# Layer 0's attention stream: a slot of four heads and one query block, scores in one set of banks

**Profiler page.** One profiled execution on the slowest core, in us unless ns is written; L12 is line 12 of the kernel. 1 busy time (PEld: TensorE's weight loads), 2 busy tenths in 40 slices (PEclk: granted clock), 3 DMA queues, 4 the chain that ended last, 5 costly groups with the idle time before them and its releaser, 6 DMA issues. The chain is left out here.

```text
span 833.9 us, 19324 instructions
## 1 busy us (share of the span) xinstructions
PE 745.6 (89%) x6352; PEld 468.1 (56%) x6352; DVE 607.5 (73%) x2058; ACT 463.0 (56%) x1485; POOL 425.5 (51%) x424
## 2 busy tenths in 40 slices
PE   6999889888869999899999999998985799999944
PEld 3766666666754444555555455786774655555523
DVE  2766787797786778899999997342347588888856
ACT  2477877674531000888988887100333578776734
POOL 4354655563003657566666666000730378888840
PEclk9999999999989999999999999999995599999976
DMA  9500000000003666400000000440468412222225
GB/s 321 205 2 2 2 2 1 2 2 2 1 0 91 170 169 168 124 2 1 2 2 1 2 2 1 163 165 26 123 249 206 131 56 76 77 75 77 75 71 186
DMA packets 32241, 63.24 MB, mean 76 GB/s; under 512 B 6592, under 2 KB 21068, under 8 KB 31280
## 3 DMA queue, kind: packets, MB, share of 16 engines
q1 hardware_dynamic: 20704, 41.40, 15.5%
q0 software_dynamic: 4896, 11.95, 4.6%
q10 hardware_dynamic: 6544, 8.67, 3.9%
HBM read 41.01 MB, written 9.84 MB: 61 GB/s over the span
## 5 line engine op out<-in xcount | busy, mean ns | idle before, releaser
L1430 ACT ACTIVATE a_room<-a_room,a_nm 128x257 f32<-128x257 f32 x256 | 127.3, 499 | 87.5 <-DVE a_nm L1267 87.5
L1471 POOL TENSOR_TENSOR a_room<-a_room,a_rd 128x1024 f32<-128x1024 f32 x64 | 121.2, 1893 | 52.7 <-DVE a_rd L1275 51.5
L1267 DVE CUSTOM_DVE_ANT_0 a_room<-a_ps,table,NSK 128x256 f32<-128x256 f32 x256 | 107.9, 478 | 0.4 <-PE a_ps L1125 0.4
L838 ACT ACTIVATE l_Pr<-l_Sm,l_nm 128x128 f32<-128x128 f32 (+1 forms) x192 | 88.3, 461 | 32.9 <-DVE l_nm L658 18.9
L924 POOL TENSOR_TENSOR l_Pr<-l_Pr,l_rd 128x256 f32<-128x256 f32 (+1 forms) x80 | 81.9, 1041 | 46.8 <-DVE l_rd L672 46.6
L1125 PEld LDWEIGHTS a_ps<-room 64*128 64x128 f32 x512 | 44.2, 186 | 53.9 <-DVE a_nm L1267 48.8
L1125 PE MATMUL a_ps<-room 64*128 64x256 f32 x512 | 72.3, 402 | 1.4 <-DVE a_nm L1267 1.4
L1247 DVE SCALAR_TENSOR_TENSOR a_room<-a_ps,BQK,table 128x512 f32<-128x512 f32 x80 | 56.4, 747 | 19.0 <-PE a_ps L1206 19.0
L1206 PE MATMUL a_ps<-a_room,W 128*128 128x512 f32 x160 | 69.7, 593 | 0.0
L1153 PE MATMUL a_psO<-a_room,room 128*64 128x512 f32 x256 | 68.8, 617 | 0.0
L1477 POOL TENSOR_TENSOR a_room<-a_room 128x512 f32<-128x512 f32 x20 | 25.4, 1269 | 72.8 <-DVE a_room L1247 72.8
(11 more groups left out here) (333 smaller groups left out, 1782.9 us busy)
## 6 DMA issues: line engine op xcount, KB each, us to landing
room<-a_room SPq DMA_DIRECT2D x96, 64.0 KB, 2.0
room<-a_room ACTq DMA_DIRECT2D x96, 64.0 KB, 2.1
room<-in_w_in SPq DMA_DIRECT2D x1, 6144.0 KB, 18.4
room<-in_c_in SPq DMA_DIRECT2D x1, 4096.0 KB, 14.3
room<-pairs SPq DMA_DIRECT2D x8, 512.0 KB, 7.2
W<-in_w SPq DMA_DIRECT2D x1, 3072.0 KB, 13.2
room<-in_w_out SPq DMA_DIRECT2D x1, 3072.0 KB, 21.0
W<-in_wo SPq DMA_DIRECT2D x1, 2048.0 KB, 9.5
```

What stands on the lines that cost most here:

```text
L838: nc.scalar.activation(Pr[:, t % 4, n, 0:n_keys], Sm[:, t % 2, n, 0:n_keys], ACT.Exp, bias=nm[:, t % 2, n:n + 1], scale=-1.0, accum_out=de ...
L1267: nc.vector.tensor_tensor_reduce(out=Sm[:, t % 2, n, 0:S], in0=psS(t)[:, n // 2, n % 2, :], in1=c["window"][:, n % 2, :], scale=-1.0, scal ...
L1430: nc.scalar.activation(Pr[:, t % 4, n, :], Sm[:, t % 2, n, :], ACT.Exp, bias=nm[:, t % 2, n:n + 1], scale=-1.0, accum_out=den[:, t % 2, n: ...
L1471: pool.tensor_tensor(p, p, rd[:, t % 2, :].unsqueeze(2).to_broadcast([P, 4, S]), ALU.mult).then_inc(normed, 1)
```

**Timings so far.**

| what | before |
|---|---|
| time, median of 3 runs | 836.75 us |
| profiled execution: its time, its span | 835.85 us, 833.9 us |
| TensorE busy | 745.6 us, 89% |
| VectorE busy | 607.5 us, 73% |
| ScalarE busy | 463.0 us, 56% |
| GpSimd busy | 425.5 us, 51% |
| mean granted clock of TensorE | 0.957 |

**Computes.**

```python
# self-attention of layer 0: B, S, D = 4, 256, 256; H = 16, dk = 16
scores = jnp.einsum('bhqd,bhkd->bhqk', Q, K) / dk ** 0.5
scores = jnp.where(causal, scores, -jnp.inf)
probs = jax.nn.softmax(scores, axis=-1)
attn = jnp.einsum('bhqk,bhkd->bhqd', probs, V)
x = _layernorm(x + attn.swapaxes(1, 2).reshape(B, S, D) @ Wo)
# cross-attention of layer 0: 8 heads, keys and values from ctx; x as (B, D, L)
qk = jnp.einsum('bhdq,bhdl->bhql', qh, kh) * scale
ret = jnp.einsum('bhql,bhdl->bhdq', jax.nn.softmax(qk, axis=-1), vh)
x = _layernorm(x + gamma * ret)
...
```

**Patch.** A slot becomes four heads with one of the two query blocks: the even slot of a group has query block 0 (in self-attention 128 keys), the odd one query block 1 (256 keys). Its four score products read four different groups of 32 rows and write one bank of `psS` each, always the same four. Score(t) therefore waits for the peaks of slot t-1, where it waited for those of slot t-2. LAG goes from 2 to 3. The copies out of `psT` take two heads each, and in cross-attention they write blocks of 128 with gaps between. GpSimd scales a self-attention slot in one operation instead of two.

```diff
@@
-    LAG = 2
+    LAG = 3
...
-    def width(self, t):
-        return 3 * P if self.kind(t) == "self" else 4 * P
-
-    def keys(self, t, qt):
-        return P if self.kind(t) == "self" and qt == 0 else S
+    def keys(self, t):
+        return P if self.kind(t) == "self" and t % 2 == 0 else S
...
-        def group_of(t):
-            return t // 2
+        def turned_pair(t, a):
+
+            n_keys, heads = plan.keys(t), PT[:, (t // 2) % 2, 2 * a:2 * a + 2]
+            made = psT[:, a, 0:2 * n_keys].rearrange("p (n k c) -> p n k c", n=2, c=P)
+            if plan.kind(t) == "self":
+                return heads[:, :, (t % 2) * P:(t % 2) * P + n_keys].rearrange("p n (k c) -> p n k c", c=P), made
+            return heads.rearrange("p n (k q c) -> p n k q c", k=2, q=2)[:, :, :, t % 2], made
 
         @block.tensor
         def _(pe):
             def score(t):
-                need(pe, s["maxed"], 4 * (t - 1))
+                need(pe, s["maxed"], 4 * t)
                 kind, b, g = plan.groups[t // 2]
                 if kind == "cross" and g == 0 and t % 2 == 0:
                     pe.wait_ge(s["self_x"], 2 * b + 2)
                     if b == 0:
                         pe.wait_ge(loads["ctx"], 16)
-                for qt in range(2):
-                    for u in range(2):
-                        n = 2 * (t % 2) + u
-                        rows = slice(n * 32, (n + 1) * 32)
-                        n_keys = plan.keys(t, qt)
-                        if kind == "self":
-                            q, k = QT[rows, 4 * b + g, qt * P:(qt + 1) * P], KT[rows, 4 * b + g, 0:n_keys]
-                        else:
-                            q, k = X[rows, 2 * b + g, qt * P:(qt + 1) * P], CTX[rows, 2 * b + g, :]
-                        last = nc.tensor.matmul(psS[:, 2 * (t % 2) + u, qt, 0:n_keys], q, k,
-                                                start=True, stop=True, skip_group_check=True)
+                qt, n_keys = t % 2, plan.keys(t)
+                for n in range(4):
+                    rows = slice(n * 32, (n + 1) * 32)
+                    if kind == "self":
+                        q, k = QT[rows, 4 * b + g, qt * P:(qt + 1) * P], KT[rows, 4 * b + g, 0:n_keys]
+                    else:
+                        q, k = X[rows, 2 * b + g, qt * P:(qt + 1) * P], CTX[rows, 2 * b + g, :]
+                    last = nc.tensor.matmul(psS[:, n, 0, 0:n_keys], q, k,
+                                            start=True, stop=True, skip_group_check=True)
                 last.then_inc(s["scored"], 1)
 
             def turn(t):
                 pe.wait_ge(s["normed"], t + 1)
-                blocks = (((0, 0, 0), (1, 0, P), (1, 1, 2 * P)) if plan.kind(t) == "self"
-                          else tuple((qt, kt, kt * S + qt * P) for qt in range(2) for kt in range(2)))
-                for u in range(2):
-                    need(pe, s["copied_a" if u == 0 else "copied_v"], t)
-                    for qt, kt, at in blocks:
-                        p = Pr[:, t % 4, 2 * u + qt, kt * P:(kt + 1) * P]
-                        if u == 0:
-                            last = nc.tensor.transpose(psT[:, u, at:at + P], p, c["ident"])
+                for a in range(2):
+                    need(pe, s["copied_a" if a == 0 else "copied_v"], t)
+                    blocks = itertools.product((2 * a, 2 * a + 1), range(plan.keys(t) // P))
+                    for at, (n, kt) in enumerate(blocks):
+                        p, out = Pr[:, t % 4, n, kt * P:(kt + 1) * P], psT[:, a, at * P:(at + 1) * P]
+                        if a == 0:
+                            last = nc.tensor.transpose(out, p, c["ident"])
                         else:
-                            last = nc.tensor.matmul(psT[:, u, at:at + P], p, c["ident"], start=True, stop=True)
+                            last = nc.tensor.matmul(out, p, c["ident"], start=True, stop=True)
                     last.then_inc(s["turned"], 1)
 
             def mix(t):
@@ -516,7 +515,7 @@
 
             def x_turn(p):
                 pe.wait_ge(s["cross_x"], 2 * p + 2)
-                pe.wait_ge(s["maxed"], 4 * (slots - 1 if p < 2 else slots))
+                pe.wait_ge(s["maxed"], 4 * slots)
                 for i in range(2):
                     for k in range(KD):
                         last = nc.tensor.transpose(psR[:, p, (2 * i + k) * P:(2 * i + k + 1) * P],
@@ -652,17 +651,17 @@
             def peak(t):
                 dve.wait_ge(s["scored"], t + 1)
                 need(dve, s["expd"], 4 * (t - 1))
+                n_keys = plan.keys(t)
                 if plan.kind(t) == "self":
                     for n in range(4):
-                        n_keys = plan.keys(t, n % 2)
                         nc.vector.tensor_tensor_reduce(
-                            out=Sm[:, t % 2, n, 0:n_keys], in0=psS[:, 2 * (t % 2) + n // 2, n % 2, 0:n_keys],
+                            out=Sm[:, t % 2, n, 0:n_keys], in0=psS[:, n, 0, 0:n_keys],
                             in1=c["causal"][:, S - n_keys:S], scale=-0.25, scalar=3.0e38, op0=ALU.add, op1=ALU.min,
                             accum_out=nm[:, t % 2, n:n + 1]).then_inc(s["maxed"], 1)
                 else:
                     for n in range(4):
                         nc.vector.tensor_tensor_reduce(
-                            out=Sm[:, t % 2, n, :], in0=psS[:, 2 * (t % 2) + n // 2, n % 2, :],
+                            out=Sm[:, t % 2, n, :], in0=psS[:, n, 0, :],
                             in1=c["nothing"], scale=-INV_SQRT32, scalar=3.0e38, op0=ALU.add, op1=ALU.min,
                             accum_out=nm[:, t % 2, n:n + 1]).then_inc(s["maxed"], 1)
 
@@ -676,8 +675,7 @@
                 i = t // 2
                 if i >= 2:
                     dve.wait_ge(s["mixed"], plan.event[i - 2] + 1)
-                w = plan.width(t)
-                nc.vector.tensor_copy(PT[:, i % 2, 2 * (t % 2) + 1, 0:w], psT[:, 1, 0:w]).then_inc(s["copied_v"], 1)
+                nc.vector.tensor_copy(*turned_pair(t, 1)).then_inc(s["copied_v"], 1)
 
             def store(i):
                 kind, b, g = plan.groups[i]
...
             def keep(t):
...
-                w = plan.width(t)
-                nc.scalar.activation(PT[:, i % 2, 2 * (t % 2), 0:w], psT[:, 0, 0:w], ACT.Copy).then_inc(s["copied_a"], 1)
+                nc.scalar.activation(*turned_pair(t, 0), ACT.Copy).then_inc(s["copied_a"], 1)
...
             def norm(t):
                 pool.wait_ge(s["recip"], t + 1)
-                parts = ((0, P), (1, S)) if plan.kind(t) == "self" else ((None, S),)
...
+                n_keys = plan.keys(t)
+                p = Pr[:, t % 4, :, 0:n_keys]
+                pool.tensor_tensor(p, p, rd[:, t % 2, :].unsqueeze(2).to_broadcast([P, 4, n_keys]),
+                                   ALU.mult).then_inc(s["normed"], 1)
```

More of the change, by code:

```diff
@@ L886, in _ @@
                     keep(t - LT)
-                if t >= slots:
+                if slots <= t < slots + 2:
                     keep_xt(t - slots)
```

**Estimate beforehand.** It took a closed TensorE-VectorE loop to bound layer 0's stream: 113.6 us of VectorE's work + 96 of waits + 4 for projections = 213 us instead of 152, about 61 longer. It predicted 898 us, range 878 to 918.

**Effect.** New time over old: 1.108, so slower.

The changed kernel takes 927.54 us (median of 4 runs, 922.31 to 932.09) against 836.77 us before: ratio 1.108, 95% interval 1.104 to 1.112. It is slower by 91 us where 61 were forecast, and 9.5 us beyond the upper end of the range. The page of the changed kernel: busy time by engine, then tenths of busy time in 40 slices of about 23 us, and TensorE's granted clock.

A forecast was written before the change was run, and what follows sets the result against it.

The forecast's parts named there:

- The loop's length in a single step: Layer 0's stream, steps with 256 keys: scores 0.64, transpositions 1.56, handovers about 0.1, together 2.3 us in series with VectorE's work.
- a step with 128 keys: Layer 0's stream, 16 of 48 steps: matrix columns halve, so scores, transpositions and handovers cost 1.4 us, 22 us in all.
- The cheaper scores: Layer 0's stream: four 32-row products side by side take 0.64 us instead of 1.06 up to the first transposition.
- The total of the waits: Layer 0's stream: 74 us from 32 steps with 256 keys and 22 us from 16 with 128.
- 4 us for the output projections: Layer 0's stream: about 1 us more for each of four output projections of 1.99 us, partly under a peak.
- all of that work in series: VectorE in layer 0's stream: its own 113.6 us all come in series with TensorE's scores and transpositions.
- the term of 2.3 us per step: Layer 0's stream: 2.3 us of TensorE's scores, transpositions and handovers in each of 32 steps, together 74 us.
- The only rival in the forecast that lengthened the loop: Score products in layer 0's stream: four run no faster than two, loop 17 us longer; no separate chance given.
- The way to the other side: Layer 0's stream: loop not closed, TensorE sets the pace, scores save up to 0.42 or 0.21 us per slot, near 820 us.

**Why the forecast direction and loop were right and the size was not.**

**The cause.** The main cause of the 91 us is a loop between two engines with fixed order. The change makes the scores of a slot wait for VectorE's peaks of the slot before. VectorE issues its copy of the transposed probabilities ahead of the next peaks, that copy waits for TensorE's transpositions, and TensorE issues those behind the scores. Peak, score, turn, keep and peak are then one chain. It was shown from both sides: that one wait put into the kernel before gives 948.7 instead of 836.6 us, and the changed kernel with the transpositions issued ahead of the scores takes 842.7 instead of 927.5 us. With TensorE kept busy in its waits the changed kernel takes 897.2 us: about 60 of the 91 us are the loop's, with at most a part of them the clock's, and 30 come from TensorE's clock, which sank with the waits of the loop.

**The loop's length in a single step: right.** The forecast for a step with 256 keys was 0.64 us of scores, 1.56 us of transpositions and 0.1 us of handovers, 2.3 us in which VectorE idles. At full clock the changed kernel shows 0.64 us, 1.55 us and 2.20 us of idle time before the copy in cross-attention, 2.29 us in self-attention. For a step with 128 keys 1.4 us were forecast, and 1.41 measured. The cheaper scores were thus right too: with four products of 32 rows in four banks the first transposition starts 0.64 us after the scores do; with two and two in two banks it was 1.06 us.

**The total of the waits: close at the clock it assumed, partly by balance.** 74 + 22 = 96 us of waits were forecast, and 4 us for the output projections. With TensorE kept busy in its waits, at a clock of 0.92 to 1.00 in the stream, VectorE waited 94.7 us for the transpositions, and the kernel took 897.2 us; the forecast was 898. That the two agree to 1 us is in part luck, as two deviations offset each other in that run. The four steps with an output projection waited 3.3 to 5.5 us, one of them at half clock for most of the projection, where 1 us on top of 2.3 was forecast. Most steps in which VectorE had a layer norm to do as well waited 0.5 to 1.2 us, or not at all, since its own work covered the wait; the forecast put all of that work in series.

**The step that failed: the term of 2.3 us per step was taken from rows at full clock (2.4 GHz) and held for the whole stream.** The loop that was forecast leaves TensorE waiting in every step (measured: busy 167 of 242 us, where it was 139 of 152 before), and no term asked what its clock would do. In the changed kernel it averaged 0.81, 0.77, 0.81 and 0.79 in the four quarters of the stream, where it was 1.00 before. At 1.2 GHz VectorE waited 4.08 us in a self-attention step of 256 keys instead of 2.29. VectorE's waits for the transpositions came to 116.1 us, 21 more than with TensorE kept busy in its waits. The stage behind the stream ran partly at a lower clock as well: 0.83 in the 20 us from 285 us on, where it was 1.00 in the same stage before. Together the clock was worth 30 us, 927.5 against 897.2, and that term, left at nought, put the time outside the range. The only rival in the forecast that lengthened the loop, four score products running no faster than two at a time, did not come about.

The Trainium skill has the rule, in the page "TensorE: Matmul & The Clock Gate", section "What's actually happening": "the default state is throttled, and activity releases the throttle." The traces agree: 1.00 granted in the dense stream before, 0.77 to 0.81 in the gappy one. The same page's section "Terms" prices it as throttled time times the share of the clock that is lost. By that, a mean clock of about 0.795 over 242 us means about 99 us at half rate and an estimated 50 us lost. The kernel with the waits filled still had about 0.943 over 214 us, by the same working an estimated 12 us, and the difference of the two estimates is about 38 us. Measured from the first to the last transposition were 228.0 us without and 206.6 us with the filling, 21.4 us less, and the measurement decides. TensorE was busy in only 167 of the 242 us, so not all of the time at half rate was lost.

**The way to the other side: only half right.** The forecast said that with the loop open the cheaper scores would end near 820 us. Opening it by order alone gave 842.7 us, 6 us above the kernel before. There scores still waited 15.6 us for peaks in self-attention (3.5 us in the kernel before), transpositions waited 7.7 us for ScalarE's copies (1.1 us before), and the clock was 0.95 in most of the stream. How much of the missing 23 us is due to each was not parted.

**What to carry to other kernels.**

Before halving a buffer, write down for both engines what is issued between the release of that buffer and its next use, and follow the waits around: if the chain comes back to its start within one step, all that lies on it adds up, however idle each engine looks. Exchanging two stages in one engine's order can open it again; here that was worth 85 of 91 us, with the clock that came back with it. And where a forecast says that TensorE will wait in every step, price its work at the lower clock too, or fill the waits.

**What the runs showed of the hardware.**

In the changed kernel, where TensorE waits for VectorE in each step, its clock went between its two levels (1.2 and 2.4 GHz) all through the stream. Stretches of 3 us of the changed kernel, around the first fall and the rise behind it (busy us by engine, then the granted clock):

```profile
46.00:49.00 3.00, 2.73 (x21) 1.70 (x23) 1.61 (x13) 2.44 (x13) 1.33 (x2) 1.00 0.00 0
49.00:52.00 3.00, 0.98 (x17) 0.46 (x14) 1.59 (x9) 2.32 (x11) 1.85 (x2) 1.00 0.01 3
52.00:55.00 3.00, 1.58 (x16) 1.15 (x14) 1.33 (x10) 2.18 (x12) 1.55 (x1) 0.78 0.00 0
55.00:58.00 3.00, 3.00 (x20) 2.53 (x12) 0.00 (x0) 0.92 (x3) 0.34 (x1) 0.50 0.00 0
...
64.00:67.00 3.00, 2.56 (x28) 1.83 (x28) 0.71 (x4) 1.82 (x8) 1.25 (x1) 1.00 0.00 0
```

TensorE had been busy 0.98 us of the 3 us ahead of the stretch in which the clock fell to half (1.2 GHz), and 1.58 us of 3 in that stretch; none of its pauses in these stretches up to the fall was longer than 2.02 us. The level differs from run to run of one program, and the time with it: the four runs of the changed kernel had mean clocks of 0.904, 0.894, 0.894 and 0.887 and took 922.3, 927.0, 928.1 and 932.1 us, while the kernel before stayed within 2 us (835.9 to 837.8). 134 matrix instructions that compute nothing of use made the kernel 30 us faster.
